# Routing rows to pages taken from a counter in a two-stage attention kernel: page sums inside the first stage, pages cleared in its first units

## The chip, the core and the metric

The kernel runs on one core of one Trainium2 chip. The metric is the device time of one execution in microseconds (us). Its engines are TensorE (PE in the profile, PEld for its weight loads), VectorE (DVE), ScalarE (ACT), GpSimd (POOL) and SyncE (SP); SP, ACT and POOL also issue DMA transfers, which one set of 16 DMA engines carries out.

## The reference

```python
x = L0_attn_x                                        # 8 x 1024 x 256
x = _layernorm(x + _L0_attn_ref(x, Wq, Wk, Wv, Wo))  # 16 heads, window of 64 keys
x = _layernorm(x + _L0_ffn_ref(x, ...))

def _fff(x, node_w, node_b, w1, b1, w2, b2):         # once each for q, k, v
    cur = 0
    for _ in range(4):                               # 15 nodes choose one of 16 leaves
        score = einsum('nd,nd->n', xf, node_w[cur]) + node_b[cur]
        cur = 2 * cur + 1 + (score >= 0)
    leaf = cur - 15
    hidden = relu(xf @ w1[leaf] + b1[leaf])          # 256 -> 64
    return hidden @ w2[leaf] + b2[leaf]              # 64 -> 256
q, k, v = three such nets on the same x
return softmax(q @ k.T / 16) @ v
```

## The kernel before

The program is two blocks, one after the other. Between them every engine meets the others in a barrier (L161).

**Block 1, `window_attention`.** It goes over batches b of 1024 rows, each in two units (g = 0 and 1, eight heads each) of 64 steps (8 heads x 8 query tiles). Each step multiplies on TensorE (L740, L744), applies Relu on ACT (L850) and takes a maximum on VectorE (L1018). Between the steps lie jobs at fixed places (`JOBS`, `START`): q, k, d make the query, key and difference parts of the next unit, O the output projection of batch b-1, R and K the routing of earlier batches. SP copies the parts into stacks, head by head (`load_stack`, L427, six transfers a head): head h of the next unit is issued when this unit's head h has been used. Job q0 of a unit (ACT, L825) overwrites the parts; before it ACT waits for all eight stacks of that unit.

Routing of batch r: scores of the nodes, the tree (`sel`, a one-hot over 16 leaves for each row and net), and job K in unit (r+2, 0), which counts on TensorE how many earlier rows of the batch chose the same leaf. VectorE adds the leaf's next free row (`next_row`, which begins at `STRIDE * leaf`, a region of 8448 rows for each leaf), picks the row's own leaf (L985, L987, L989), and GpSimd scatters the normalised rows into `sorted_x` in DRAM with 24 indirect transfers a batch (`scatter`, L156), except for the last batch, whose scatters stand in block 2. The loop ends with unit (B+1, 0).

**Block 2, `leaf_attention`.** SP loads the weights of the first net, then clears with zeros what follows each leaf's last row (`clear_end`, L1288, 16 transfers a net, and 3 spare tiles, L1338). VectorE turns the counts into tables (L1683 to L1708): which leaf each tile of 256 rows belongs to, and where it starts. ACT and VectorE split the weights in two parts (L1551, L1668). Then 141 tiles (47 for each net) are loaded from `sorted_x` (SP, L1356), transposed (PE, L1437), multiplied by their leaf's weights and stored into `sorted_y` (ACT, L1608), one L1759 on VectorE for each tile. During tiles 0 to 19 SP also loads the weights of net 1, during 20 to 51 it clears for nets 1 and 2, from 52 on it loads the weights of net 2. During tiles 40 to 47 VectorE works out where each row's result lies (`places`, L1731 to L1735). GpSimd gathers the results back (L1391). After the tiles ACT and VectorE split the first batch's values (`val_part`), and 64 steps of the second attention follow; each step's normalisation on VectorE (L1795) waits for GpSimd's `rstd` (L1420), which stands behind GpSimd's gathers.

Of the kernel before, what the change touches and what calls it, by code (L numbers as in the profile page):

```python
# [39 lines left out]
STRIDE = B * S + TILE  # L40
SPARE = LEAVES * STRIDE
IN_ROWS = SPARE + TILE
OUT_ROWS = N_TILES * TILE
THRESHOLDS = B * S // TILE
TREE = 8
PICK = 3
SETUP = 4
# [26 lines left out]
TREE_AT, SCATTER_AT, SCATTER_EVERY = 27, 60, 4  # L74
# [58 lines left out]
class Shared:  # L133

    def __init__(self, nc, ctx):
# [7 lines left out]
        self.start_row = sb("start_row", [P, NETS, LEAVES])  # L143
        self.threshold = sb("threshold", [P, THRESHOLDS])
        self.tile_no = sb("tile_no", [1, TAB])
        self.next_row = [sb(f"next_row{i}", [P, NCOL]) for i in (0, 1)]
        self.slot_f = sb("slot_f", [P, B, QT * NETS])
        self.slot = sb("slot", [P, B, QT * NETS], mybir.dt.int32)
        self.sel = sb("sel", [P, B, (QT + 1) * NETS, LEAVES], BF16)
# [10 lines left out]
def window_attention(nc, x, w_q, w_k, w_v, w_o, nets, x1, keep):  # L160
    with ExitStack() as ctx:  # L161
# [11 lines left out]
        start_row, threshold, tile_no = keep.start_row, keep.threshold, keep.tile_no  # L173
        next_row, slot_f, slot, sel = keep.next_row, keep.slot_f, keep.slot, keep.sel
# [49 lines left out]
        row = rest[:, 0:QT * NCOL].rearrange("p (t l) -> p t l", l=LEAVES)  # L224
        earlier = sb("earlier", [P, P], BF16)
# [57 lines left out]
        s_tables = sem("counting_tables")  # L283
# [67 lines left out]

        def scatters(b, g, step):
# [15 lines left out]
        def _(sp):  # L368
# [3 lines left out]
            def unit(b, g):  # L372
# [21 lines left out]
            def residual(b):  # L394
# [4 lines left out]
                sp.dma_start(y[:, (b - 1) % 2], x_tiles(x, b - 1)).then_inc(s_xres, 16)  # L399

# [36 lines left out]
        def _(pool):  # L437
            n = 0

            def const(ins):  # L440
# [45 lines left out]
                                    base=-1, pattern=[[1, P]], channel_multiplier=-1).then_inc(s_nz, 1)  # L486

            def table(i):

                if i < LEAVES:  # L490
                    nc.gpsimd.memset(start_row[:, :, i:i + 1], float(STRIDE * i)).then_inc(s_tables, 1)
                elif i < LEAVES + THRESHOLDS:
                    k = i - LEAVES
                    nc.gpsimd.memset(threshold[:, k:k + 1], float(TILE * k)).then_inc(s_tables, 1)
                elif i < LEAVES + THRESHOLDS + TAB:
                    k = i - LEAVES - THRESHOLDS
                    nc.gpsimd.memset(tile_no[:, k:k + 1], float(k)).then_inc(s_tables, 1)

            def unit(b, g):
                u = 2 * b + g  # L500
                for s in range(STEPS):
# [94 lines left out]
        def _(pe):  # L596
# [8 lines left out]
            def job(b, g, j, kind, i, part):  # L605
# [23 lines left out]
                if kind == "K":  # L629
                    blocks = sel[:, b - 2].rearrange("p (t n) l -> p t (n l)", n=NETS)  # L630
# [165 lines left out]
            batches(unit)  # L796

# [82 lines left out]
        def _(dve):  # L880
# [5 lines left out]
            nc.vector.memset(sel[:, :, QT * NETS:, :], 0.0).then_inc(s_tree, 1)  # L886
# [5 lines left out]
            def job(b, g, j, kind, i):  # L892
# [16 lines left out]
                if kind == "K":  # L909
                    r = b - 2  # L910
                    known = next_row[(r - 1) % 2][:] if r else start_row[:].rearrange("p n l -> p (n l)")
                    dve.wait_ge(s_tables, LEAVES)
                    wait(dve, s_parts, before(PROJ, b, g, j))
                    nc.vector.tensor_tensor(row.rearrange("p (t n) l -> p t (n l)", n=NETS),
                                            p_job[:, 0:QT * NCOL].rearrange("p (t k) -> p t k", t=QT),
                                            known.unsqueeze(1).to_broadcast([P, QT, NCOL]), ALU.add).then_inc(s_pick, 1)
# [88 lines left out]
            def unit(b, g):  # L1005
                cur = 0 <= b < B
                u = 2 * b + g
                if u == 0:
                    nodes_low()
# [849 lines left out]
```

## Time and profile before

| | |
|---|---|
| device time, median of 3 runs | 2202.19 us (2201.46 to 2204.79) |
| the profiled execution | 2191.09 us, its span 2189.3 us |
| PE busy | 1936.6 us, 88% |
| VectorE busy | 1609.1 us, 73% |
| ACT busy | 1349.4 us, 62% |
| GpSimd busy | 909.2 us, 42% |
| mean granted clock of TensorE | 0.954 |

The profile is one execution. A busy share is an average over the two blocks, which have different limits; so the places around the change are read one by one.

### The profile page before, as it was taken

The page shows a single profiled execution, that of the slowest core. Times are in us where ns is not written, and L with a number is a line of the kernel's source. Part 1 is how long each engine was busy: PE and PEld are TensorE (multiplying, and loading weights), DVE is VectorE, ACT ScalarE, POOL GpSimd, SP SyncE. Part 2 cuts the span into 40 slices and gives each one's busy share as a digit, 9 for nine tenths or more (in the row PEclk, how much of TensorE's full clock was granted, in tenths as well). Part 3 has the DMA queues.
Part 4 walks back from the last instruction along what each step waited for, and adds up shares of the span by engine and source line. Part 5 has one row for each costly group of instructions (what it writes and reads, how often), then busy time and mean ns, then how long its engine had stood idle before and what let it go on. Part 6 is the DMA issues. An engine that isn't in the chain of part 4 may idle for free. (4 is left out here: it accounts for less than half of the span.)

```text
span 2189.3 us, 44618 instructions
## 1 busy us (share of the span) xinstructions
PE 1936.6 (88%) x14349; PEld 1541.7 (70%) x14349; DVE 1609.1 (73%) x4187; ACT 1349.4 (62%) x2511; POOL 909.2 (42%) x1400
## 2 busy tenths in 40 slices
PE   3999999999999999999999850777889589999997
PEld 2567767676676676676676740766778579999997
DVE  2687887977878868869879435697979367777775
ACT  2688887887787777878777502564757244444442
POOL 4432443564455645645654345000020655555511
PEclk8999999999999999999999755999999899999999
DMA  3556645655656476466546129998777333333311
GB/s 65 109 74 97 113 66 106 112 103 117 111 94 130 90 125 119 86 135 101 100 105 118 54 77 289 329 333 257 258 263 235 111 93 95 97 95 96 95 40 39
DMA packets 194337, 280.94 MB, mean 128 GB/s; under 512 B 46989, under 2 KB 107450, under 8 KB 194106
## 3 DMA queue, kind: packets, MB, share of 16 engines
q1 hardware_dynamic: 144362, 172.14, 37.9%
q0 software_dynamic: 29440, 68.98, 10.8%
q10 hardware_dynamic: 20304, 36.97, 4.5%
q8 instruction: 117, 1.92, 0.4%
q14 instruction: 114, 0.93, 0.1%
HBM read 104.16 MB, written 92.27 MB: 90 GB/s over the span
## 5 line engine op out<-in xcount | busy, mean ns | idle before, releaser
L1018 DVE CUSTOM_DVE_ANT_0 above<-p_half,above 128x512 f32<-128x512 f32 x1024 | 684.3, 683 | 196.6 <-ACT above L850 147.2
L850 ACT ACTIVATE above<-p_diff 128x512 f32<-128x512 f32 x1024 | 603.4, 606 | 204.2 <-PE p_diff L740 178.8
L740 PE MATMUL p_diff<-d_stack,q_stack 96*128 96x512 bf16 x1024 | 392.5, 386 | 19.7 <-DMA d_stack<-d_parts 13.7
L744 PE MATMUL p_half<-k_stack,q_stack 96*128 96x512 bf16 x1024 | 386.7, 380 | 11.0 <-DVE row_max L1018 8.9
L1391 POOL DMA_INDIRECT raw<-sorted_y,place x192 | 205.6, 1071 | 387.3 <-DMA sorted_y<-y_tile 332.1
L789 PEld LDWEIGHTS p_pv<-v_win,w_win 128*128 128x128 f32 x2048 | 298.7, 194 | 43.0 <-ACT w_win L875 3.8
L789 PE MATMUL p_pv<-v_win,w_win 128*128 128x34 f32 x2048 | 286.2, 265 | 1.0 <-ACT w_win L875 1.0
L156 POOL DMA_INDIRECT sorted_x<-y,slot x192 | 201.9, 1051 | 86.6 <-issue 49.0
L1647 ACT ACTIVATE pt_hi<-p_one 128x512 fp32r<-128x512 f32 x128 | 69.7, 596 | 247.1 <-PE p_one L1518 247.1
L740 PEld LDWEIGHTS p_diff<-d_stack,q_stack 96*128 96x128 bf16 x1024 | 138.5, 136 | 74.9 <-issue 31.3
L869 ACT ACTIVATE w_win<-p_win 128x512 f32<-128x512 f32 x256 | 154.4, 603 | 40.3 <-PE p_win L765 35.3
L580 POOL TENSOR_TENSOR att<-total,inv 128x128 f32<-128x128 f32 x128 | 49.4, 403 | 274.9 <-DVE inv L1057 225.7
L1427 PE MATMUL p_out<-val_hi,pt_hi 128*128 128x256 f32 x512 | 149.9, 293 | 0.7 <-DVE sum L1825 0.7
L1427 PE MATMUL p_out<-val_hi,pt_lo 128*128 128x256 f32 x512 | 144.6, 282 | 0.0
L1427 PE MATMUL p_out<-val_lo,pt_hi 128*128 128x256 f32 x512 | 144.6, 282 | 0.0
L744 PEld LDWEIGHTS p_half<-k_stack,q_stack 96*128 96x128 bf16 x1024 | 101.6, 100 | 56.8 <-DVE row_max L1018 40.9
L1437 PE MATMUL p_one<-ident,x_tile 128*128 128x128 f32 x564 | 88.8, 282 | 55.5 <-DMA x_tile<-sorted_x 55.0
L875 ACT ACTIVATE w_win<-w_win 128x1024 f32<-128x1024 f32 x128 | 137.7, 1076 | 0.1
L1759 DVE TENSOR_TENSOR y_tile<-p_pair,b 128x512 f32<-128x512 f32 x141 | 97.6, 692 | 37.9 <-DMA sorted_y<-y_tile 24.5
L1805 DVE TENSOR_REDUCE top<-p_pair 128x1 f32<-128x1024 f32 x64 | 78.3, 1223 | 54.9 <-PE p_pair L1427 54.1
L556 POOL DMA_DIRECT2D q_stack<-m_parts x192 | 99.7, 524 | 38.8 <-POOL m_parts L549 35.1
L1741 DVE TENSOR_TENSOR tile_t_lo<-p_one,tile_t_hi 128x512 fp32r<-128x512 f32 x141 | 96.3, 683 | 23.2 <-ACT tile_t_hi L1571 22.8
(222 smaller groups left out, 4970.9 us busy)
## 6 DMA issues: line engine op xcount, KB each, us to landing
x_tile<-sorted_x SPq DMA_DIRECT2D x141, 256.0 KB, 4.4
sorted_y<-y_tile ACTq DMA_DIRECT2D x141, 256.0 KB, 3.9
q_stack<-q_parts SPq DMA_DIRECT2D x256, 96.0 KB, 3.3
k_stack<-k_parts SPq DMA_DIRECT2D x256, 96.0 KB, 4.2
sorted_x<-zeros SPq DMA_DIRECT2D x51, 256.0 KB, 5.3
d_stack<-d_parts SPq DMA_DIRECT2D x256, 48.0 KB, 3.8
v_win<-v_tiles POOLq DMA_DIRECT2D x16, 544.0 KB, 5.0
v_win<-v_tiles POOLq DMA_DIRECT2D x32, 272.0 KB, 6.1
```

The lines of the kernel that those rows point to most:

```text
L156: pool.indirect_dma_start(self.xs[n][:, :], bass.IndirectOffsetOnAxis(ap=where, axis=0), self.y[:, b % 2, t, :], None, bounds_check=IN_ROW ...
L556: pool.dma_start(q_stack[row:row + 1, 2 * i:2 * i + 2, :], m_parts[:, part, :]).then_inc(s_mrow, 16)
L740: nc.tensor.matmul(p_diff[s % 2][:], qs, d_stack[0:SPLIT_ROWS, h, :], start=True, stop=True).then_inc(s_diff, 1)
L744: nc.tensor.matmul(p_half[s % 3][:], qs, k_stack[0:SPLIT_ROWS, h, HALO + S // 2:HALO + S], start=True, stop=True).then_inc(s_half, 1)
L789: ins = nc.tensor.matmul(p_pv[:, 2 * DV * t:2 * DV * t + 2 * DV].rearrange("p (n d) -> p n d", n=2), w_win[:, h % 2, P * t:P * t + P], v_w ...
L850: nc.scalar.activation(above[:, s % 4], p_diff[s % 2][:], ACT.Relu).then_inc(s_above, 1)
L869: nc.scalar.activation(w_win[:, h % 2, 512 * half:512 * half + 512], p_win[:], ACT.Exp, scale=DH ** -0.5).then_inc(s_e1, 1)
L875: nc.scalar.activation(w_win[:, h % 2], w_win[:, h % 2], ACT.Exp).then_inc(s_ww, 1)
L1018: nc.vector.tensor_tensor_reduce(out=above[:, s % 4], in0=p_half[s % 3][:], in1=above[:, s % 4], scale=1.0, scalar=-3.0e38, op0=ALU.add, o ...
L1391: pool.indirect_dma_start(raw[b % 2][:, n, t, :], None, ys[n][:, :], bass.IndirectOffsetOnAxis(ap=where, axis=0), bounds_check=OUT_ROWS - ...
L1427: ins = nc.tensor.matmul(out_, l, r, start=first and n == 0, stop=last and n == 2)
L1759: nc.vector.tensor_tensor(yo[:, j % 3], p_y[j % 2].rearrange("p (t c) -> p t c", t=2), b2[n % 2][:, bass.ds(leaf * C, C)].unsqueeze(1).to_ ...
```

## The change

Rows no longer go to a region for each leaf. A net has one counter of used pages of 256 rows. When a batch's rows overflow the room that a leaf has left in its page, the leaf takes the next pages from the counter. A row's place is then final in block 1, tile i of a net is page i, and block 2 needs no tables of starts, no clearing and no `places`. For it, job K compares ranks with the room left, `place` runs 35 small steps a batch on VectorE over 27 steps of the program, starting where the three slot steps stood, and keeps which leaf owns which page. 36 transfers of 1 MB clear all pages (12 for each net) in block 1, two behind each head's stack load, from the first unit on. Scatters start 14 steps later. The loop ends with unit (B+1, 1), so that the last batch's places are worked out ahead of the barrier. In block 2 the first batch's values are split within the second attention's loop.

```diff
-STRIDE = B * S + TILE
-SPARE = LEAVES * STRIDE
-IN_ROWS = SPARE + TILE
+CLEAR = 8 * P
+CLEARS = 12
+IN_ROWS = CLEARS * CLEAR
-PICK = 3
-SETUP = 4
+PICK = 2
+PLACE = 35
+SETUP = 3
-TREE_AT, SCATTER_AT, SCATTER_EVERY = 27, 60, 4
+TREE_AT, PLACE_AT, SCATTER_AT, SCATTER_EVERY = 27, 56, 74, 4
+PLACE_STEPS = [0, 1, 2] + [3 + k // 2 for k in range(18)] + [13, 14, 15] + [16 + k for k in range(11)]
...
             unit(B + 1, 0)
+            unit(B + 1, 1)
...
                 for h in range(GH):
                     if 0 <= u + 1 < 2 * B:
                         load_stack(b, g, h)
+                    for k in (2 * (QT * u + h), 2 * (QT * u + h) + 1):
+                        if 0 <= k < NETS * CLEARS:
+                            clear(k // CLEARS, k % CLEARS)
...
+            def clear(n, k):
+
+                wait_alone(sp, s_nz, 6)
+                rows = xs[n][CLEAR * k:CLEAR * k + CLEAR, :].rearrange("(p i j) c -> p i (j c)", p=P, j=2)
+                sp.dma_start(rows, zeros[:].unsqueeze(1).to_broadcast([P, CLEAR // P // 2, 2 * C])).then_inc(s_clear, 16)
...
                         pool.wait_ge(s_slot, r + 1)
+                        pool.wait_ge(s_clear, 16 * NETS * CLEARS)
...
                 if kind == "K":
-                    nc.vector.tensor_tensor(row..., p_job..., known..., ALU.add).then_inc(s_pick, 1)
-                    nc.vector.tensor_tensor(next_row[r % 2][:], known, p_job[:, QT * NCOL:(QT + 1) * NCOL],
-                                            ALU.add).then_inc(s_jdone, 1)
+                    nc.vector.tensor_copy(got[:], p_job[:, QT * NCOL:(QT + 1) * NCOL]).then_inc(s_pick, 1)
+                    nc.vector.tensor_tensor(beyond..., ranks, room..., ALU.is_ge).then_inc(s_pick, 1)
+                    nc.vector.tensor_tensor(row..., ranks, into..., ALU.add).then_inc(s_jdone, 1)
...
-                    for lag in (3, 4, 5):
-                        for j, kind, i in jobs(b, g, s, lag):
-                            if kind == "K":
-                                slots(b - 2, lag)
+                    for r, k in placing(b, g, s):
+                        place(r, k)
...
             batches(unit)
+            dve.wait_ge(s_place, PLACE * B)
+            nc.vector.tensor_reduce(page_leaf[:], owner..., mybir.AxisListType.X, ALU.add).then_inc(s_owned, 1)
+            dve.wait_ge(s_lt, 1)
+            nc.vector.tensor_copy(tile_leaf..., p_job[0:1, 0:NETS * TAB])
...
-            for n in range(NETS):
-                sp.dma_start(xs[n][SPARE:SPARE + TILE, :]..., zeros[:]).then_inc(s_spare, 16)
-            sp.wait_ge(s_tab, TAB_ZERO)
-            for q in range(4):
-                for at_row in loaded(mybir.EngineType.SP, zero_at, 4 * q, 4, SPARE - TILE):
-                    clear_end(sp, 0, at_row)
...
-                if 40 <= j < 40 + B:
-                    places(j - 40)
...
-            for half in (0, 1):
-                val_part(0, half)
...
+                if g == 1:
+                    val_part(0, 0)
+                    val_part(0, 1)
```

The order of SP's program in the first unit after the change, where it loads the stacks of the next unit. Before, no row with `zeros` stands in this block.

```order
39 L465 DMA d_stack<-d_parts 48x1x512 x2
40 L437 DMA sorted_x<-zeros 512x1x512 x2
41 L465 DMA q_stack<-q_parts 48x1x1024 x2
42 L465 DMA k_stack<-k_parts 48x1x1024 x2
43 L465 DMA d_stack<-d_parts 48x1x512 x2
44 L437 DMA sorted_x<-zeros 512x1x512 x2
45 L465 DMA q_stack<-q_parts 48x1x1024 x2
```

So two transfers of 1 MB stand between one head's six stack transfers and the next head's.

VectorE's order after job K of batch 2, before the change (`rest` is `row`; L1018 is the maximum of a step):

```order
1507 L914 TENSOR_TENSOR rest<-p_job,next_row 128x384
1508 L917 TENSOR_TENSOR next_row<-next_row,p_job 128x48
1509 L1018 ISA above,row_max<-p_half,above 128x512
1511 L985 TENSOR_TENSOR rest<-rest,sel 128x384
1512 L1018 ISA above,row_max<-p_half,above 128x512
1514 L987 TENSOR_REDUCE slot_f<-rest 128x24
1515 L1018 ISA above,row_max<-p_half,above 128x512
1517 L989 CAST slot<-slot_f 128x24
```

The same place after the change (`go` holds `beyond`, `state` the counters; the maximum is L1142 now):

```order
1576 L954 COPY got<-p_job 128x48
1577 L955 TENSOR_TENSOR go<-p_job,state 128x384
1578 L957 TENSOR_TENSOR rest<-p_job,state 128x384
1581 L1070 TENSOR_TENSOR rest<-rest,sel 128x384
1584 L1072 TENSOR_REDUCE slot_f<-rest 128x24
1587 L1074 TENSOR_TENSOR go<-go,sel 128x384
1591 L1042 TENSOR_TENSOR over<-got,state 128x48
1592 L1044 TENSOR_SCALAR pages<-over 128x48
1602 L1055 TENSOR_TENSOR upto<-pages 128x3x15
1603 L1053 COPY upto<-upto 128x3x2
1636 L1077 TENSOR_TENSOR rest<-go,more 128x384
1640 L1081 TENSOR_REDUCE slot_more<-rest 128x24
```

Three slot steps became 35 steps, which reach over the end of unit (r+2, 0) and 19 steps into unit (r+2, 1), among the output projection's rows.

The first rows of the second attention on VectorE, after the change; before, L1772 (the values' low part) stood ahead of the first of them:

```order
3709 L1814 TENSOR_REDUCE top<-p_pair 128x1
3711 L1810 RECIPROCAL inv_mass<-mass 128x1
3712 L1814 TENSOR_REDUCE top<-p_pair 128x1
3714 L1824 TENSOR_TENSOR pt_lo<-p_one,pt_hi 128x512 x2
3715 L1785 TENSOR_TENSOR val_lo_27266<-raw_27256,val_hi_27264 128x1024 x2
```

The values now come behind the maxima of the first two steps.

## Rows read from the trace of the kernel before

**Rows 1.** The page's engines, and DMA in 40 slices of 54.7 us.

```profile
PE 1936.6 (88%) x14349; PEld 1541.7 (70%) x14349; DVE 1609.1 (73%) x4187; ACT 1349.4 (62%) x2511; POOL 909.2 (42%) x1400
...
DMA  3556645655656476466546129998777333333311
```

**Rows 2.** Windows over the first units: start:end, length, busy times, clock, DMA share, GB/s.

```profile
108.00:148.00 40.00, 39.04 (x308) 25.93 (x308) 33.75 (x106) 35.38 (x64) 10.64 (x70) 1.00 0.79 107
...
170.00:219.00 49.00, 48.25 (x375) 36.47 (x376) 35.01 (x108) 38.81 (x70) 11.12 (x24) 1.00 0.72 108
...
242.00:289.00 47.00, 45.62 (x364) 32.91 (x363) 42.80 (x136) 37.00 (x68) 11.59 (x25) 1.00 0.69 94
```

**Rows 3.** ACT's timeline at job q0 of unit 1; then all ACT `q_parts` by releaser.

```profile
148.31 0.60 ACT L825 ACTIVATE q_parts<-p_job 128x512 bf16<-128x512 f32 x1 [0.72 <-DMA d_stack<-d_parts]
...
  DMA d_stack<-d_parts: 16.9, 9
```

**Rows 4.** Window of block 2 in which zeros are written, POOL alone shown.

```profile
1343.00:1356.00 13.00, 7.63 (x6) 0.50 1.03 400
```

**Rows 5.** VectorE's timeline at job K of batch 2: start, length.

```profile
548.43 0.55 DVE L914 TENSOR_TENSOR rest<-p_job,next_row 128x384 f32<-128x384 f32 x1
548.90 0.19 DVE L917 TENSOR_TENSOR next_row<-next_row,p_job 128x48 f32<-128x48 f32 x1
549.01 0.68 DVE L1018 CUSTOM_DVE_ANT_0 above<-p_half,above 128x512 f32<-128x512 f32 x1
```

**Rows 6.** Windows from there: columns after the length PE, PEld, DVE, ACT, POOL.

```profile
549.00:557.00 8.00, 7.79 (x62) 5.05 (x61) 7.89 (x26) 7.18 (x14) 1.36 (x2) 1.00 0.85 122
557.00:579.50 22.50, 22.50 (x180) 17.55 (x180) 19.80 (x66) 16.67 (x31) 9.79 (x16) 1.00 0.70 108
579.50:594.30 14.80, 13.42 (x107) 8.85 (x106) 14.30 (x44) 11.28 (x21) 7.79 (x11) 1.00 0.70 156
```

**Rows 7.** Timeline around the barrier: end of block 1, start of block 2.

```profile
1270.37 0.69 DVE L940 TENSOR_TENSOR y<-p_job,y 128x512 f32<-128x512 f32 x1 [1.74 <-PE p_job L602]
...
1307.92 0.56 DVE L914 TENSOR_TENSOR rest<-p_job,next_row 128x384 f32<-128x384 f32 x1 [2.14 <-PE p_job L635]
...
1312.87 1.84 POOL L1381 MEMSET w<- 128x1024 f32 x2 [7.92 <-POOLq L161]
...
1319.82 0.20 DVE L1693 TENSOR_TENSOR upto<-n_tiles 128x45 f32<-128x45 f32 x1
...
1321.21 0.18 DVE L1693 TENSOR_TENSOR upto<-upto 128x24 f32<-128x24 f32 x1
```

**Rows 8.** Timeline of block 2 up to the first tile.

```profile
1315.24 1.83 SPq L1284 DMA_DIRECT2D w<-in_L_ffn_q_w  x2
...
1355.87 0.47 ACT L1580 ACTIVATE w_tile<-w 128x320 fp32r x1 [4.88 <-issue]
...
1360.97 1.09 PE L1437 MATMUL p_one<-ident,x_tile 128*128 128x128 f32 x4 [53.09 <-DMA x_tile<-sorted_x]
...
1364.74 0.56 PE L1449 MATMUL p_pair<-ones_r,w_tile 128*64 128x256 f32 x1
```

**Rows 9.** Windows with L1759 alone (one a tile): length, busy (tiles), clock, DMA; then L1731's starts.

```profile
1364.74:1420.20 55.46, 13.84 (x20) 0.93 1.03 323
...
1420.20:1469.40 49.20, 14.53 (x21) 1.00 0.95 341
...
1540.00:1600.00 60.00, 19.37 (x28) 1.00 0.76 246
...
L1731 DVE TENSOR_TENSOR row<-sel,shift x8: 548/548/557, 1469.4 to 1492.8; 128x384 f32<-128x384 bf16 x8
```

**Rows 10.** Timeline at the start of the second attention.

```profile
1705.10 1.01 POOL L1391 DMA_INDIRECT raw<-sorted_y,place  x1 [79.29 <-DMA sorted_y<-y_tile]
...
1752.11 1.01 POOL L1391 DMA_INDIRECT raw<-sorted_y,place  x1 [0.31 <-issue]
...
1754.11 0.41 DVE L1795 TENSOR_SCALAR sum<-sum,mean_var,rstd 128x256 f32<-128x256 f32 x1 [13.34 <-POOL rstd L1420]
```

More of the change, by code:

```diff
@@ L172, in window_attention @@
         ident, neg_half, y = keep.ident, keep.neg_half, keep.y
-        start_row, threshold, tile_no = keep.start_row, keep.threshold, keep.tile_no
-        next_row, slot_f, slot, sel = keep.next_row, keep.slot_f, keep.slot, keep.sel
+        slot, tile_leaf, xs = keep.slot, keep.tile_leaf, keep.xs
         ones = sb("ones", [P, 1])
@@ L224, in window_attention @@
         row = rest[:, 0:QT * NCOL].rearrange("p (t l) -> p t l", l=LEAVES)
+        sel = sb("sel", [P, (QT + 1) * NETS, LEAVES], BF16)
+        slot_f = sb("slot_f", [P, QT * NETS])
+        slot_more = sb("slot_more", [P, QT * NETS])
+        state = sb("state", [P, 7, NCOL])
+        count, cap, room, base, into, owner = (state[:, i] for i in range(6))
+        used = state[:, 6, 0:NETS]
+        got = sb("got", [P, NCOL])
+        over = sb("over", [P, NCOL])
+        pages = sb("pages", [P, NETS, LEAVES])
+        upto = [sb(f"upto{i}", [P, NETS, LEAVES]) for i in (0, 1)]
+        first = sb("first", [P, NETS, LEAVES])
+        fresh = sb("fresh", [P, NCOL])
+        more = sb("more", [P, NCOL])
+        step_a = sb("step_a", [P, NCOL])
+        step_b = sb("step_b", [P, NCOL])
+        leaf_id = sb("leaf_id", [P, NETS, LEAVES])
+        page_no = sb("page_no", [P, 1])
+        page_leaf = sb("page_leaf", [P, NETS])
+        zeros = sb("zeros", [P, 2 * C])
+        beyond = go[:].rearrange("p t k -> p (t k)")
         earlier = sb("earlier", [P, P], BF16)
@@ L350, in route_job, with placing @@
             return (r + 1, 1, JOBS[1].index(f"R{i}")) if i < 3 else (r + 2, 0, JOBS[0].index("R3"))
+        def placing(b, g, step):
+            for r in range(B):
+                now = STEPS * (2 * b + g - 2 * (r + 2)) + step - PLACE_AT
+                for k in range(PLACE):
+                    if PLACE_STEPS[k] == now:
+                        yield r, k
         def scatters(b, g, step):
@@ L486, in _ @@
                                     base=-1, pattern=[[1, P]], channel_multiplier=-1).then_inc(s_nz, 1)
+            nc.gpsimd.memset(zeros[:], 0.0).then_inc(s_nz, 1)
             def table(i):
                 if i < LEAVES:
[L491 to L497, printed above, removed]
+                    nc.gpsimd.memset(leaf_id[:, :, i:i + 1], float(i)).then_inc(s_leaf_id, 1)
             def unit(b, g):
@@ L796, in _ @@
             batches(unit)
+            pe.wait_ge(s_owned, 1)
+            for n in range(NETS):
+                ins = nc.tensor.transpose(p_job[0:1, TAB * n:TAB * n + TAB], page_leaf[0:TAB, n:n + 1],
+                                          ident[0:TAB, 0:TAB])
+            ins.then_inc(s_lt, 1)
         @block.scalar
@@ L956, in decide @@
                 dve.wait_ge(s_tree, 1 + TREE * r)
+                wait(dve, s_place, PLACE * r)
                 nc.vector.tensor_tensor(
@@ L1194, in leaf_attention @@
         s_blo = [sem(f"bias_lo{n}") for n in range(NETS)]
-        s_pstep = sem("place_step")
-        s_place = sem("places")
-        s_tab = sem("table_step")
         s_scat = [sem(f"last_batch_scattered{n}") for n in range(NETS)]
-        s_spare = sem("spare_tile_cleared")
-        s_zero = [sem(f"leaf_ends_cleared{n}") for n in range(NETS)]
         s_xl = [sem(f"x_tile_loaded{i}") for i in range(X_TILES)]
@@ L1237, in leaf_attention @@
         block = ctx.enter_context(nc.Block())
-        TAB_ZERO = 2
-        TAB_NET = [TAB_ZERO + 10 + 8 * (n + 1) for n in range(NETS)]
         def batch_rows(t, b):
@@ L1381, in _ @@
                 nc.gpsimd.memset(w1[i][:, :, 4, :].bitcast(F32), 0.0).then_inc(s_set, 1)
-            nc.gpsimd.memset(zeros[:], 0.0).then_inc(s_set, 1)
             nc.gpsimd.memset(neg_half[:], -0.5).then_inc(s_set, 1)
@@ L1687, in _ @@
-            step(nc.vector.tensor_reduce(n_tiles[:].rearrange("p n l -> p (n l)"), above[:],
-                                         mybir.AxisListType.X, ALU.add))
-            have = n_tiles
-            for i, by in enumerate((1, 2, 4, 8)):
-                to = upto[i % 2]
-                step(nc.vector.tensor_copy(to[:, :, 0:by], have[:, :, 0:by]))
-                step(nc.vector.tensor_tensor(to[:, :, by:], have[:, :, by:], have[:, :, 0:LEAVES - by], ALU.add))
-                have = to
@@ L1789, in _ @@
                     qk_part(0, early_job(j))
-            for half in (0, 1):
-                val_part(0, half)
             def normalise(g):
```

238 lines of the change are left out of this document (120 added, 118 removed).

## The prediction

> **What bounds the kernel now.** I read the page's engine table first, then the windows of the stretches that the diff touches, then the timelines there. TensorE is busy 88% of the span and VectorE 73% [rows 1]: the first is the bound of most stretches, but an engine with a quarter of its time free may still be full where work is added. So the places count, not the shares. The same line of the page shows DMA at half to two thirds in block 1 (slices 2 to 23), full at the start of block 2, and nearly idle in the second attention.
>
> In the first two units, where the clears go, TensorE is busy 39 of 40 us and 48 of 49, and the DMA engines are busy 0.79 and 0.72 of the time at only 107 GB/s [rows 2]: the stack transfers are many small pieces, and cost engine time, not bytes. ACT's job q0 waited 0.72 us for `d_stack` there, and all such waits in the kernel are 16.9 us in nine [rows 3]. So the stack copies land just when the next unit's parts must be overwritten; that chain has no slack at all, and stands beside TensorE as a second bound.
>
> Around VectorE's added steps, VectorE itself is the bound: busy 7.89 of 8 us, then 19.80 of 22.5 and 14.30 of 14.8 [rows 6].
>
> **The clears.** What one costs is read where zeros are written now: 400 GB/s at a DMA share of 1.03 [rows 4]. A clear of 1.05 MB is then 2.6 us of all 16 engines. With two behind each head's stacks, and the first head's ahead of the window, 14 clears, 14.7 MB, fall among the stacks of head 1 to 7 in each of the first two units, and 4 in the third. They go by the same queue as the stacks, so the next head's copies stand behind them, and q0 behind those. In engine time: unit 0 has 0.79 x 40 = 31.6, and 14 x 2.62 x 1.03 = 37.8 is added; together 69.4, at the full share of 1.03 it takes 67.4 us where there were 40: +27. Unit 1: 0.72 x 49 = 35.3, with 37.8 it is 73.1, or 71 us for 49: +22. Unit 2: 0.69 x 47 = 32.4 and 10.8 make 43.2, or 42 us, within its 47; I take +2 (0 to 4) for lumps. Sum **+51**.
>
> The other bound goes by bytes: if the engines write zeros while small pieces wait for their answers, unit 0 moves 4.3 and 14.7 MB, at 400 GB/s 47.5 us, +7; unit 1 moves 5.3 and 14.7 MB, 50 us for 49, +1. Sum +8. Between +8 and +51 I take the upper, since a share is counted as time in which an engine has a transfer, and where two queues are busy together in block 2 the share of 1.03 gives only 323 GB/s [rows 9] against 400 for zeros alone: mixing did not add up there. Above it: 400 GB/s came from plain tiles of the same source, and 10% worse with lumps would be +62.
>
> A rule speaks on this. The Trainium skill, page "DMA: Bandwidth & Descriptors", section "Two DMAs through the same engine are not ordered", says that descriptors of one ring start in order but are pipelined; by it small copies and zeros could overlap, and the sum would lie near the +8 end. The trace has no two such kinds on one queue. The same page's section "Specifications" gives a fabric ceiling of 435 GB/s; at that figure the 19 MB of unit 0 would want 44 us, so even then more than the 40 there are.
>
> **Placing on VectorE.** K0 used to be one add over 384 columns (548.43 to 548.90, 0.47 from start to start) and one over 48 (0.11 more) [rows 5], then three slot steps. Now there are, beyond those: one compare of 384 (0.47), two products of 384 (0.94), one more reduction of 384 (0.46) and small steps: 18 in pairs at two a step, and 11 singles. The second of two dependent small steps starts 0.23 after the first (six steps from 1319.82 to 1321.21) [rows 7], an independent one costs 0.11. A pair is 0.11 + 0.25 = 0.36, nine pairs 3.2; eleven singles 1.3; the addition of slots 0.1. Sum 6.5 us a batch. Idle in the 45 us from there are 0.11 + 2.7 + 0.5 = 3.3 us [rows 6]. If all idle time were usable, 3.2 is left; if none, 6.5. I take the middle, 4.7, as idle time there is in bits behind ACT and TensorE. For batches 0 to 5 in the loop that is **+28** (19 to 39). TensorE goes behind VectorE here, since the maxima and the output projection's adds release its buffers. The scatters start 14 steps later; they are moved past GpSimd's later steps, which have gaps, and SP's reload of y waits a while longer, which I cost at 0: it is needed a unit later. With that cover gone it would be some us each.
>
> **The boundary.** The barrier ended at 1312.87, and GpSimd had then waited 7.92 us in its own queue's L161 [rows 7], behind the last scatters; K0 of batch 7 was at 1307.92 and three slot steps took it to about 1310. Now batch 6's placing stands in the tail, where VectorE had 1.74 us of idle ahead of a projection row [rows 7] and similar gaps: +4.7 like the others, K0 at 1312.6. Behind it come 35 steps in a chain: five wide ones at 0.55 (2.8), 30 small at 0.23 (6.9), the three reads of K0 (1.1), then a reduction, three transposes on TensorE, a cast and the barrier (2.2): 13.0, so the barrier ends at 1325.6 for 1312.87, 12.7 later. SP's weight loads start at 1315.24 now and some 12.4 later then (one memset less ahead). But the first layer (1364.74) waited for an x tile behind the clears: TensorE idled 53.09 us up to 1360.97, while ACT had the leaf's weights at 1355.87 [rows 8]. With clears and tables gone x tiles come at once, and the weights are last: 1355.87 + 12.4 = 1368.3, first layer at 1370, **+5** (3 to 8). The removed table steps (L1683 to L1708) lay beside the weight loads; taking them away gives nothing more.
>
> **The tiles.** A free-running tile takes 60 / 28 = 2.14 us (1540 to 1600) [rows 9]. While SP cleared for nets 1 and 2, 21 tiles took 49.2 us at a DMA share of 0.95, 2.34 each: 0.2 x 21 = -4. `places`: eight L1731 from 1469.4 to 1492.8 are 3.34 a tile, 1.2 too much eight times: -10. In tiles 0 to 19 the net's weights share the engines (20 tiles in 55.46 us, share 1.03), 12.6 over the free rate; six x tiles and six weight transfers are now loaded while ACT still splits the first weights, so some of it goes: -4 (0 to -8). Sum **-18** (-10 to -24).
>
> **Values split later.** VectorE's first L1795 waited 13.34 us for `rstd` until 1754.11, and GpSimd was at its 36 gathers from 1705.10 to 1752.11, 1.31 us apart [rows 10]. TensorE may begin its first steps some us sooner, but all of them end at that wait: **0**, up to -2. No cost either: the values are needed behind it.
>
> **Sum.** 51 + 28 + 5 - 18 = +66. The profiled execution took 2191.09 us, so 2257 for one like it; it lies 11 us under the median of the three runs, 2202.19, to which I add the same: **2268 us**. That term by term would be 2245 to 2285 with this mechanism.
>
> **The rivals.**
> - *Clears overlap the stacks* (chance 0.20). For it: 107 GB/s at a share of 0.79 leaves bytes free [rows 2]; against it: the 323 GB/s above. Clears then cost 8 to 25, I say 15: 15 + 28 + 5 - 18 = +30, 2232. This is where the skill's pipelining rule leads.
> - *Placing hides* (0.10). VectorE's idle time suffices through the maxima's buffers; placing costs 8 in all: 51 + 8 + 5 - 18 = +46, 2248.
> - *Faster* (0.08). Stack copies keep ahead of the clears, block 1 stays TensorE's, and only 5 - 18 = -13 is left: 2189. The point from which it decides is q0: `d_stack` must land no later than at 148 us, for it had no slack [rows 3].
> - *The queue is blocked for others too* (0.07). Row-maximum and window transfers of GpSimd's queue also stand behind a saturated DMA, ACT and VectorE are late within the steps: +20 to +30 more, 2290 to 2300.
>
> **How the numbers follow.** The main case has 0.55. The range is to hold 8 in 10: it goes down to the lower part of the first rival (8 for clears, 19 for placing, -18, +5: +14, 2216) and up to 62 + 39 + 8 - 18 = +91, cut to 2292. A measurement of this kernel tells about 0.2% (4.4 us) from no change. Faster 0.08, the third rival; same 0.02; slower 0.90.
>
> **What would show it.** In the profile after: ACT idle some 20 us ahead of `q_parts` released by `d_stack` in units 1 and 2, with a DMA share of 1.0 from 108 us on; if those units are as long as before, the clears' term is wrong. In six later even units the 45 us behind K0 should have VectorE at 95% or more, and be 4 to 5 us longer; if it has the same length, placing hid. The first layer should stand 1370 - 1325.6 = 44 us behind the barrier, for 52 now; tiles 20 to 50 at 2.14 us; L1795's counterpart still released by `rstd`. Most dangerous is the clears' term, the largest, which rests on shares being additive.

## The result, and the profile after

The changed kernel takes 2283.8 us (median of 9 runs, 2281.58 to 2292.41) against 2197.96 us (10 runs of the kernel before beside it): ratio 1.0397, 95% interval 1.0378 to 1.0416. It is 86 us slower, where +66 was forecast. Its profiled execution has a span of 2284.3 us, 95.0 more than that of before. The profiled execution of before (2191.09 us) lay some 7 us under the median and that of the changed kernel (2286.09 us) 2 us above its own, so 95 and 86 are the same difference seen by two measures.

The page after, the lines that answer to [rows 1]:

```profile
PE 1964.1 (86%) x14352; PEld 1559.5 (68%) x14352; DVE 1630.4 (71%) x4391; ACT 1353.2 (59%) x2511; POOL 897.7 (39%) x1320
...
DMA  3696985755575656646655612897977433333311
```

VectorE has 204 instructions more and only 21 us more busy time; that it is *less* busy by share tells nothing, since the span grew. DMA is near full in slices 3 to 5, where it was half full.

**Where the 95 us went.** Five marks split the span: the first maximum (a step's row maximum on VectorE), the first of unit 4 (the 257th), the last maximum, the first tile's `y_tile` (the addition that ends a tile), the last tile's. Units are counted from 0. The first and last maxima are in the groups of that line (L1018 before, L1142 after; minimum, median and maximum ns, then first and last start):

```profile
L1018 DVE CUSTOM_DVE_ANT_0 above<-p_half,above x1024: 621/690/693, 49.7 to 1228.4; 128x512 f32<-128x512 f32 x171
```

```profile
L1142 DVE CUSTOM_DVE_ANT_0 above<-p_half,above x1024: 622/690/694, 50.6 to 1335.8; 128x512 f32<-128x512 f32 x171
```

| stretch | before | after | change | forecast |
|---|---|---|---|---|
| units 0 to 3 (clears) | 49.7 to 329.2 | 50.6 to 411.0 | +81 | +51 |
| units 4 to 15 (placing) | to 1228.4 | to 1335.8 | +26 | +28 |
| to the first tile's `y_tile` | to 1372.0 | to 1483.6 | +4 | +5 |
| 141 tiles | to 1701.0 | to 1795.0 | -18 | -18 |
| second attention | to the end | to the end | +1 | 0 |

The missing 0.9 us lies ahead of the first mark. Four terms came out within 3 us. The clears were 30 us too small, and this is nearly the whole error. Unit by unit, units 1, 2 and 3 are 42.5, 32.5 and 5.9 us longer, each by the clears among the copies issued in the unit before it. These are single executions: with the same clears, the profile of experiment 5 has 40.0, 30.9 and 1.0.

**Clears.** ACT's job q0 of unit 1, in the timeline after; in [rows 3] it started at 148.31 after 0.72 us:

```profile
187.27 0.60 ACT L864 ACTIVATE q_parts<-p_job 128x512 bf16<-128x512 f32 x1 [33.11 <-DMA d_stack<-d_parts]
```

That is 39.0 us later, with 14 clears ahead of it. The windows after, two within that stretch and one behind it (length, five engines' busy time, clock, DMA share, GB/s), against 0.79 and 107 GB/s in [rows 2]:

```profile
125.00:135.00 10.00, 8.68 (x73) 5.33 (x70) 8.49 (x27) 8.36 (x15) 2.19 (x5) 1.00 0.99 257
165.00:175.00 10.00, 0.00 (x0) 0.00 (x0) 0.00 (x0) 0.00 (x0) 0.00 (x0) 0.50 0.98 257
189.00:212.00 23.00, 22.67 (x158) 15.15 (x156) 18.13 (x53) 19.32 (x37) 14.22 (x22) 0.93 0.13 47
```

The DMA engines are full, every compute engine stands still from 165 to 175 us, and right behind it DMA idles at 0.13. TensorE's granted clock fell to 0.50 (1.2 GHz) while it stood, and is 0.93 on average behind. Unit 1 is 42.5 us longer, 3.5 more than the 39.0 by which q0 is late; how much of that is the clock was not separated.

SP's timeline shows where the stack copies go. Before, one head, then the step to the last head:

```profile
113.20 1.20 SPq L427 DMA_DIRECT2D q_stack<-q_parts  x2
114.45 1.24 SPq L427 DMA_DIRECT2D k_stack<-k_parts  x2
115.72 1.48 SPq L427 DMA_DIRECT2D d_stack<-d_parts  x2
117.35 1.21 SPq L427 DMA_DIRECT2D q_stack<-q_parts  x2
...
137.51 1.53 SPq L427 DMA_DIRECT2D d_stack<-d_parts  x2
141.78 1.20 SPq L427 DMA_DIRECT2D q_stack<-q_parts  x2
```

After:

```profile
135.68 2.79 SPq L465 DMA_DIRECT2D q_stack<-q_parts  x2
138.51 3.37 SPq L465 DMA_DIRECT2D k_stack<-k_parts  x2
141.92 2.42 SPq L465 DMA_DIRECT2D d_stack<-d_parts  x2
144.43 2.50 SPq L437 DMA_DIRECT2D sorted_x<-zeros  x2
147.09 2.63 SPq L465 DMA_DIRECT2D q_stack<-q_parts  x2
149.76 2.66 SPq L465 DMA_DIRECT2D k_stack<-k_parts  x2
152.46 1.93 SPq L465 DMA_DIRECT2D d_stack<-d_parts  x2
154.49 1.25 SPq L437 DMA_DIRECT2D sorted_x<-zeros  x2
155.89 1.33 SPq L465 DMA_DIRECT2D q_stack<-q_parts  x1
```

Before, a head's six copies took 4.15 us here, and 4.4 on average from 113.20 to 134.99; SP issued one each 0.6 us. After, two heads take 155.89 - 135.68 = 20.2 us, 10.1 each; two clears at the 2.62 us of [rows 4] are 5.2 of it, and 4.9 are left for the six copies. SP's issue of a copy now lasts 1.0 to 1.8 us. So the stack copies keep all of the time that they took alone and some 0.5 us a head more, and the zeros come on top. From head to head that is 5.7 us more, 40 for seven heads, and 39.0 came out since SP had stood idle before from 139.0 to 141.8 us, ahead of the last head's copies: a slack of 2.7 us.

That zeros and copies go one after the other can be read from the DMA rate itself. This is 160 to 185 us in 40 slices, in which no compute engine does anything and only SP's queue moves bytes:

```profile
GB/s 406 390 315 134 98 95 102 100 82 102 352 393 403 396 400 396 387 393 302 118 105 95 102 90 89 92 216 395 396 403 400 406 403 393 377 187 102 98 105 93
```

It changes between the 400 GB/s of zeros alone and the 100 GB/s of copies alone (107 in [rows 2]), some 5 us each, and no stretch in which both move side by side lies between.

**Placing.** Count K0 and what follows in VectorE's timeline after. (The K0 shown ahead as batch 2's is that of the second batch, number 1, and here it is the same one.)

```profile
636.65 0.20 DVE L954 COPY got<-p_job 128x48 f32<-128x48 f32 x1
636.77 0.55 DVE L955 TENSOR_TENSOR go<-p_job,state 128x384 bf16<-128x384 f32 x1
637.23 0.55 DVE L957 TENSOR_TENSOR rest<-p_job,state 128x384 f32<-128x384 f32 x1
637.70 0.68 DVE L1142 CUSTOM_DVE_ANT_0 above<-p_half,above 128x512 f32<-128x512 f32 x1
...
640.46 0.35 DVE L1074 TENSOR_TENSOR go<-go,sel 128x384 bf16<-128x384 bf16 x1
```

The window that answers to the three of [rows 6] (45.3 us together, VectorE busy 41.98):

```profile
637.30:686.30 49.00, 44.42 (x346) 31.39 (x346) 47.68 (x167) 35.56 (x63) 15.33 (x24) 1.00 0.72 110
```

It is 3.7 us longer and holds 5.7 us more of VectorE's work. TensorE does the same 346 matmuls as before from 549.0 to 594.3, and VectorE is busy 97%.

**The barrier and the first tile.** VectorE, then GpSimd, then TensorE in their timelines after, against [rows 7, 8]:

```profile
1422.86 0.55 DVE L955 TENSOR_TENSOR go<-p_job,state 128x384 bf16<-128x384 f32 x1
...
1433.85 0.20 DVE L1203 TENSOR_REDUCE page_leaf<-state 128x3 f32<-128x48 f32 x1
1434.54 0.30 DVE L1206 CAST tile_leaf<-p_job 1x144 int32<-1x144 f32 x1 [0.49 <-PE p_job L833]
...
1435.11 1.84 POOL L1460 MEMSET w<- 128x1024 f32 x2 [10.24 <-POOLq L157]
...
1477.53 0.45 PE L1526 MATMUL p_pair<-ones_r,w_tile 128*64 128x256 f32 x1 [8.06 <-DVE tile_t_lo L1754]
```

From K0 to the barrier are 12.2 us (13.0 forecast), and from the barrier to the first layer 42.4 (44 forecast, 51.9 before). K0 itself came 87.1 us behind the last maximum, for 79.6 before: 7.5 later, where 4.7 was forecast.

**Tiles and values.** Windows with L1772 alone (tiles 20 to 39, then 40 to 47), against [rows 9]; then the first normalisation, against [rows 10]:

```profile
1526.80:1574.00 47.20, 13.84 (x20) 0.96 0.71 234
1574.00:1591.70 17.70, 5.56 (x9) 1.00 0.67 207
```

```profile
1847.61 0.41 DVE L1804 TENSOR_SCALAR sum<-sum,mean_var,rstd 128x256 f32<-128x256 f32 x1 [19.69 <-POOL rstd L1497]
```

The eight tiles of `places` take 17.7 us where they took 27.1. By the starts of `y_tile`, tiles 0 to 19 are 5.1 us shorter, 20 to 39 0.9, 40 to 47 9.4 and 48 to 51 2.7; the others are as before. The normalisation still waits for `rstd`, 52.6 us behind the last tile's `y_tile` (53.1 before); VectorE only came to this wait sooner, and waits longer.

### The profile page after: what moved, and what is told of

Read it like the earlier page. It is cut to its first block and busy times, and to the rows that moved or that the text cites. A ratio compares the mean times of both kernels' runs of the same rounds, so it can differ in the third digit from the quotient of the medians.

```text
span 2284.3 us, 44541 instructions
## 1 busy us (share of the span) xinstructions
PE 1964.1 (86%) x14352; PEld 1559.5 (68%) x14352; DVE 1630.4 (71%) x4391; ACT 1353.2 (59%) x2511; POOL 897.7 (39%) x1320
## 5 line engine op out<-in xcount | busy, mean ns | idle before, releaser
L1142 DVE CUSTOM_DVE_ANT_0 above<-p_half,above 128x512 f32<-128x512 f32 x1024 | 686.2, 683 | 190.9 <-ACT above L889 147.6
L1469 POOL DMA_INDIRECT raw<-sorted_y,slot x192 | 203.5, 1060 | 364.3 <-DMA sorted_y<-y_tile 309.2
L152 POOL DMA_INDIRECT sorted_x<-y,slot x192 | 197.3, 1027 | 101.8 <-DVE slot L1112 50.3
L791 PE MATMUL p_win<-outside,ident_b 128*128 128x512 bf16 x256 | 100.7, 393 | 74.7 <-ACT w_win L908 73.1
L1772 DVE TENSOR_TENSOR y_tile<-p_pair,b 128x512 f32<-128x512 f32 x141 | 97.6, 692 | 32.7 <-DMA sorted_y<-y_tile 19.7
```

Of the source, the lines that this page charges most:

```text
L152: pool.indirect_dma_start(self.xs[n][:, :], bass.IndirectOffsetOnAxis(ap=where, axis=0), self.y[:, b % 2, t, :], None, bounds_check=IN_ROW ...
L791: nc.tensor.matmul(p_win[:].rearrange("p (i j) -> p i j", j=WIN), ident_b[:], outside[:].unsqueeze(1).to_broadcast([P, NBLK // 2, WIN]), s ...
L1142: nc.vector.tensor_tensor_reduce(out=above[:, s % 4], in0=p_half[s % 3][:], in1=above[:, s % 4], scale=1.0, scalar=-3.0e38, op0=ALU.add, o ...
L1469: pool.indirect_dma_start(raw[b % 2][:, n, t, :], None, ys[n][:, :], bass.IndirectOffsetOnAxis(ap=where, axis=0), bounds_check=OUT_ROWS - ...
```

## Experiments

Each is compared with the kernel before on the same chip. The lengths of stretches are between the same marks as in the table above.

**1. The clears behind the last head.**

```diff
+GAP = {-1: 8, 0: 8, 1: 5, 2: 8, 3: 7}
...
                 for h in range(GH):
                     if 0 <= u + 1 < 2 * B:
                         load_stack(b, g, h)
-                    for k in (2 * (QT * u + h), 2 * (QT * u + h) + 1):
-                        if 0 <= k < NETS * CLEARS:
-                            clear(k // CLEARS, k % CLEARS)
+                n, done = GAP.get(u, 0), sum(v for w, v in GAP.items() if w < u)
+                for k in range(done, done + n):
+                    clear(k // CLEARS, k % CLEARS)
```

> The changed kernel, but its 36 clears stand behind the last head's stack copies of a unit instead of between the heads: 8, 8, 5, 8 and 7 in the five first streams, where the trace of before shows the DMA engines idle (share 0.01 from 148 to 170 us). Theory (the clears cost time only because they lie in one queue ahead of stack copies that have no slack before job q0): nearly all of the 82 us that the first three units lost comes back, and lengths of units 0 to 3 are within 3 us of before; 2204 to 2216 us. Rival (1 MB of zeros costs its 2.6 us wherever it lies, since other transfers wait for it): 2260 or more.

2205.5 us against 2196.1, ratio 1.0063 (1.0043 to 1.0084). Units 0 to 3 are 3.3 us longer than before, where they were 81 longer. Windows of this kernel:

```profile
150.00:170.00 20.00, 19.43 (x149) 13.40 (x147) 15.78 (x46) 16.49 (x31) 12.19 (x19) 1.00 1.03 383
170.00:214.00 44.00, 42.98 (x352) 31.34 (x350) 33.98 (x106) 38.24 (x70) 13.44 (x27) 1.00 0.74 107
```

Eight clears, some 8 MB, now pass in one unit while TensorE is busy 19.4 of 20 us. Nearly all that the clears cost was their place in time; units 4 to 15 are +26 here too, which is the placing alone.

**2. One clear behind each head.**

```diff
-                    for k in (2 * (QT * u + h), 2 * (QT * u + h) + 1):
-                        if 0 <= k < NETS * CLEARS:
-                            clear(k // CLEARS, k % CLEARS)
+                    k = QT * u + h
+                    if 0 <= k < NETS * CLEARS:
+                        clear(k // CLEARS, k % CLEARS)
```

> The changed kernel with one clear behind each head's stacks instead of two, so over 4.5 units instead of 2.25. Theory (in each stream the stack copies' engine time and the clears' add, and there is no slack to hide any): units 0 to 3 are longer by 15, 10, 9 and 9 us, 43 in all instead of 82, 2245 us (2235 to 2255). Rival (each clear costs the same 2.3 us wherever between stacks it stands): 82 us again, 2284. Rival (one clear a head fits into gaps): 2205.

2267.3 us, ratio 1.0326 (1.0302 to 1.0351): outside what the theory and both rivals gave. ACT's q0 in its timeline:

```profile
167.66 0.60 ACT L864 ACTIVATE q_parts<-p_job 128x512 bf16<-128x512 f32 x1 [19.75 <-DMA d_stack<-d_parts]
```

19.4 us later than before for 7 clears, beside 39.0 for 14: 2.8 us a clear, with 7 as with 14. From head to head are 7.4 us with one clear, 10.1 with two, 4.4 with none. Units 1 to 4 are 23, 17, 14 and 13 us longer, 67 together, where my additive engine time gave 43. Elapsed time adds, with nothing free below it but the 2.7 us of slack; the 21% that the share of 0.79 seemed to leave was not there.

**3 and 4. The clears on other queues.** At the same steps in both, two each four steps from step 53 of unit 0 on, issued by ACT in the one and by GpSimd in the other; SP issues none:

```diff
...
+                    for p in range(NETS * CLEARS // 2):
+                        if STEPS * u + s == STEPS * (p // GH) + 53 + 4 * (p % GH):
+                            clear(2 * p // CLEARS, 2 * p % CLEARS)
+                            clear((2 * p + 1) // CLEARS, (2 * p + 1) % CLEARS)
```

> The changed kernel, its clears at about the same times and in the same pairs (two each four steps, from step 53 of unit 0 on), but issued by ACT on ACT's own queue, so that no stack copy stands behind a clear in its queue. Theory of the prediction (engine time adds, whichever queue): q0 of units 1 and 2 waits as long, 2284 us or a little less. Rival (what costs is the place in the queue: with two queues the engines take turns by packets, stack packets of 250 ns against zeros of 80 ns, so stacks keep three quarters of the engines and the clears fall behind into the idle stretch): the first units lose 13 to 20 us each instead of 42 and 32, 2235 us (2225 to 2250).

> The changed kernel with the same pairs of clears at the same times as in the run on ACT's queue (two each four steps from step 53 of unit 0 on), now issued by GpSimd on its own queue, since ACT itself had stood some 5 us at a time issuing them. Theory (the elapsed time of zeros and stack copies adds on the DMA engines, whichever queue they come from): units 1 and 2 are 30 us longer each again, 2275 to 2290. Rival (the place in SP's queue is what costs; with two queues the stack copies keep their share and zeros fall behind into the idle stretch): units 1 and 2 are 13 to 20 us longer, 2235 to 2250.

On ACT's queue 2280.7 us, ratio 1.0385 (1.0357 to 1.0413), units 0 to 3 +77. It can't decide: the stack copies' wait at q0 fell to 6.9 us, but ACT itself stood, as its waits from 120 to 230 us show (us in total, times, longest):

```profile
ACT above L881 <- issue: 14.2, 4, 5.0
ACT w_win L915 <- issue: 13.6, 5, 5.4
...
ACT q_parts L855 <- DMA d_stack<-d_parts: 6.9, 1, 6.9
```

On GpSimd's queue 2277.1 us, ratio 1.0360 (1.0338 to 1.0382), units 0 to 3 +74. All waits in the same stretch, and its DMA issues from 110 to 185 us (KB, median us to landing):

```profile
PEld p_win L793 <- DMA q_stack<-m_parts: 20.3, 2, 10.3
...
ACT q_parts L866 <- DMA d_stack<-d_parts: 16.4, 1, 16.4
```

```profile
sorted_x<-zeros POOLq DMA_DIRECT2D x16, 1024.0 KB, 22.2
q_stack<-q_parts SPq DMA_DIRECT2D x16, 96.0 KB, 9.0
```

The zeros do fall behind (22.2 us to landing, for 5.7 in the same stretch of the changed kernel). But the copies are slowed as well, though no clear stands in their queue: 9.0 us to landing, for 2.9 before and 6.7 in the changed kernel. What is not lost at q0 is lost where TensorE waits for `m_parts`' copies, which stand in GpSimd's queue behind the clears. The sum is nearly the same. Neither run is a clean test of the queue, since each delayed other work of its engine; a queue that carries clears alone was not tried. The Trainium skill, page "DMA: Bandwidth & Descriptors", section "Issuing engines are not separate DMA queues", says that transfers end up on the same 16 engines whoever issued them. Both runs agree with it: +77 and +74 us, for +81 from SP's queue.

**5. Placing cut to the old three steps.** The compare, the copy of the counts and 32 steps are left out; `row` gets its two additions of before, and the cast is of a constant row number, so each row goes to the row of its own number and all tiles use the first leaf:

```diff
...
-PLACE = 35
+PLACE = 3
...
-                    nc.vector.tensor_copy(slot[:, r, :], slot_f[:]).then_inc(s_slot, 1)
+                    nc.vector.tensor_scalar(slot[:, r, :], own_row[:], float(S * r), None, ALU.add).then_inc(s_place, 1)
```

> The changed kernel with 32 of the 35 placing steps and the compare left out: only the three slot steps and K0's two additions of before are left, and each row goes to its own number's row, so all tiles use the first leaf. Clears, late scatters and the second block are as in the changed kernel. Theory (VectorE is full there, each batch loses 4.3 us to its added steps, and the last batch's chain of steps stands ahead of the barrier): block 1's main loop ends 24 us sooner (20 to 27), the barrier another 10 us sooner, of which all reaches the first tile: 2249 us (2240 to 2258). Rival (what block 1 loses behind the clears is the later scatters and not VectorE's steps): 2270 to 2284.

2245.6 us, ratio 1.0238 (1.0212 to 1.0265), in the range of the theory. Units 4 to 15 are 2.5 us longer than before and not 25.6. So within the units the later scatters, which this kernel keeps, cost at most those 2.5 us. But the theory's second part failed: the barrier was to come 10 us sooner, and the first tile follows the last maximum after 142.2 us instead of 147.8, 5.6 sooner. That the total fits is partly luck, as units 0 to 3 (+72.4 for +81) and the tiles (306.3 us for 311.4) were shorter too. GpSimd's timeline shows why:

```profile
1389.86 1.06 POOL L153 DMA_INDIRECT sorted_x<-y,slot  x1 [0.30 <-issue]
1399.08 1.84 POOL L1403 MEMSET w<- 128x1024 f32 x2 [8.17 <-POOLq L158]
```

VectorE's last row, the cast of `tile_leaf`, ended at 1391.95, but the barrier ended at 1399.08, 8.2 us behind GpSimd's last scatter; before, it ended 7.9 us behind it [rows 7]. The last scatter ended 3.0 us ahead of K0 before, and ends 2.2 us behind it here. So the later scatters do hold up the barrier, by some 5 us; in the changed kernel this is hidden, as VectorE's chain takes longer still (the barrier ends 10.2 us behind the last scatter).

**6. The tiles' old work put back** (into spare buffers, on top of experiment 1):

```diff
+                if 20 <= j < 20 + 2 * LEAVES:
...
+                    sp.dma_start(spare[0][TILE * (j - 20):TILE * (j - 19), :]..., zeros2[:]).then_inc(s_spare, 16)
...
+                if 40 <= j < 40 + B:
+                    places(j - 40)
```

> The version with the clears behind the last head's stacks, and in the second block the work that the change took out of the tiles put back on idle buffers: 32 clears of 256 rows on SP in tiles 20 to 51 (into spare memory) and eight times the four steps of the places on VectorE in tiles 40 to 47. Theory (these were the cost of the tiles): tiles 20 to 51 take 12 to 16 us longer, 4 of it in tiles 20 to 39 and 10 in tiles 40 to 47; 2218 us (2214 to 2222). Rival (what made the tiles faster is the six tiles and six weight transfers that are loaded ahead): within 3 us of the same kernel without the added work, 2206.

2221.5 us, ratio 1.0124 (1.0099 to 1.0148) for 1.0063 without. Tiles 20 to 39 take 49.2 us for 46.5, tiles 40 to 47 take 27.8 for 17.2: +2.7 and +10.6, where the expectation had 4 and 10. The 10.6 is clear. The 2.7 is not: in the profiles of the other experiments, none of which has these clears, tiles 20 to 39 take 46.5 to 48.3 us. All 141 tiles are 16.4 us longer than in experiment 1, some 4 of them in stretches where nothing was added. Tiles 0 to 19 hold none of the added work: they took 48.3 us before, 43.2 in the changed kernel.

**7. Values split first again** (the two `val_part` calls put back ahead of the loop, on top of experiment 1).

> The version with the clears behind the last head's stacks, and the first batch's values split ahead of the second attention's loop, as before the change. Theory (all first steps end at VectorE's wait for GpSimd's rstd, which stands behind the gathers): the same within 2 us, 2206. Rival (the later split saves TensorE's wait at the start): 2210 to 2215.

2207.6 us, ratio 1.0033 (1.0014 to 1.0051), for 1.0063 (1.0043 to 1.0084) with the late split. The intervals touch; if there is a difference, the late split is the slower one. In the traces of experiments 1 and 7 the first normalisation stands 52.6 us behind the last tile with either order; this is experiment 7's:

```profile
1770.37 0.41 DVE L1808 TENSOR_SCALAR sum<-sum,mean_var,rstd 128x256 f32<-128x256 f32 x1 [13.08 <-POOL rstd L1498]
```

**8 and 9. Page sums on GpSimd or on VectorE.** Both have the clears behind the last head (the second with one fewer at the start and one more at the end), and both do the 11 steps that only the next batch needs from step 27 of the odd unit on. In the first GpSimd does the page sums, in the second VectorE (which is otherwise as experiment 10):

```diff
+UPDATE_AT = 35
+PLACE_STEPS = [0, 1, 2, 13, 14, 15, 16]
+COUNT_STEPS = [1 + k // 2 for k in range(22)]
+UPDATE_STEPS = [UPDATE_AT + k for k in range(11)]
...
+                    for r, k in placing(b, g, s, COUNT_STEPS):
+                        count_step(r, k)
```

> The version with the clears behind the last head's stacks (8, 8, 5, 8, 7), and VectorE's placing made shorter where VectorE is full: the page sums (18 of the 35 steps, 22 as plain operations) run on GpSimd, and the 11 steps that only the next batch needs run on VectorE from step 27 of the odd unit on, where it is busy 0.7 to 0.8. On VectorE stay two wide products, two reductions and three small ones. Theory (VectorE's own time there is the cost): block 1 loses 1 to 2.5 us a batch instead of 4.1, 6 to 15 us in all instead of 25; 2187 to 2197 us, faster than the kernel before by 0 to 9 us. Rival (GpSimd's steps are now late for the values that others wait for, or the two engines slow each other): 2206 or more.

> The same, but the page sums of all batches stay on VectorE (22 plain steps, two a program step), so that only the 11 steps for the next batch are moved to where VectorE is idle. Theory (VectorE's time between K0 and step 32 of the odd unit is the cost, 0.11 to 0.12 us a small step): per batch 2.5 to 3 us more than with the sums on GpSimd, six times, 15 to 18 us: 2206 us (2202 to 2210). Rival (the two engines share what the sums cost, or small steps fit into gaps): within 5 us of the version on GpSimd, 2192 to 2195.

With GpSimd 2194.8 us, ratio 0.9991 (0.9977 to 1.0005); units 4 to 15 are +8.2 instead of +26. With VectorE 2210.3 us, ratio 1.0076 (1.0050 to 1.0102), units 4 to 15 +26.1. So moving 11 steps to a stretch where VectorE is partly idle brought nothing that shows beside four more page steps (22 plain ones for 18), while taking the sums off VectorE brought 18 us. The cleanest pair is the second of these against experiment 10, which differs from it only in who does the sums of all batches but the last: 2210.3 and 2191.5 us on the same chip.

**10. The best version: the last batch's sums on VectorE.**

```diff
-GAP = {-1: 8, 0: 8, 1: 5, 2: 8, 3: 7}
+GAP = {-1: 7, 0: 8, 1: 5, 2: 8, 3: 8}
...
+                        if r < B - 1:
+                            count_step(pool, nc.gpsimd, r, k)
...
+                if r == B - 1 and k < 7:
+                    return
```

> The version with page sums on GpSimd, with three things changed: the last batch's page sums run on VectorE (on GpSimd they took 7.5 us of a chain in which everything waits, on VectorE 4.1 in the changed kernel), the last batch's seven steps that only a next batch would need are left out, and the clears stand 7, 8, 5, 8, 8. Theory (from the last batch's count to the barrier every step is on the path): the second block starts 4 to 6 us sooner than in that version, 2190 us (2187 to 2193), 0.1 to 0.5% faster than the kernel before. Rival (the barrier waits for the scatters of the batch before anyway): the same as that version, 2195.

2191.5 us against 2194.4, ratio 0.9986 (0.9971 to 1.0001). From K0 to the barrier are 10.7 us, for 15.8 in experiment 8, where VectorE waited for GpSimd's last sum:

```profile
1336.97 0.56 DVE L1090 TENSOR_TENSOR rest<-go,more 128x384 f32<-128x384 bf16 x1 [7.13 <-POOL more L570]
```

Those 5.1 us fit the theory (4 to 6). The first tile stands 145.8 us behind the last maximum, for 149.7: 3.9 us sooner, a distance that differs by as much between kernels that are the same there (146.1 in experiment 1, 149.0 in 7). In time of the whole kernel experiments 8 and 10 can't be told apart. By the ratios (1.0397 less 0.9986, of some 2195 us) it is 90 us faster than the changed kernel, and level with the kernel before to within the measurement; a gain of 3 us is not proved.

## Why the prediction was right, and where it was not

The direction, the order of the terms and four of five sizes held. That the total stayed in the range (2216 to 2292) owes something to luck: the clears cost 81 us, 19 above the 62 that were the range's own upper end for them, and the 95 us between the profiles exceed the +91 of that end. It held as the other terms came out at their middle.

- **The clears, the failed size.** The step was "In engine time: unit 0 has 0.79 x 40 = 31.6, and 14 x 2.62 x 1.03 = 37.8 is added; together 69.4, at the full share of 1.03 it takes 67.4 us". It took the unused 0.21 of the share as room. The runs show none: 7 clears delayed q0 by 19.4 us and 14 by 39.0, 2.8 us each, and the DMA rate changes between that of zeros and that of copies. Without that room the sum would have been 14 x 2.62 = 37 for unit 0, 37 for unit 1 and 10 for unit 2: 84, against 81 measured here and 72 with the same clears in experiment 5. Part by part it fits less well (42.5, 32.5 and 5.9), so the closeness of 84 and 81 is no proof of its own. "No slack at all" was nearly so: 2.7 us. A stream that ends just as it is needed must be costed by its elapsed time and not by its busy share. Why the copies can't use the rest of the engines was not tried.
- **Overlap** (the first rival, +15) is out: it was 66 us too low. The Trainium skill, page "DMA: Bandwidth & Descriptors", section "Two DMAs through the same engine are not ordered", says that descriptors of one queue start in order but are pipelined. No overlap of copies and zeros shows here, neither in the time nor in the DMA rate, which goes from 400 to 100 GB/s and back. The rivals "Placing hides" (8 us in all, 25.6 measured) and "Faster" are out as well.
- **The mechanism** is shown: with the clears in the idle stretch 78 of the 81 us come back (experiment 1). The rival of a blocked GpSimd queue hardly came about in the changed kernel (TensorE waited for `m_parts`' copies for 1.7 us at most from 108 to 250 us); it did when the clears were issued there (experiment 4).
- **Placing**, 28 forecast, 25.6 measured, and 23 of it vanish with the steps (experiment 5). Per batch it is 4.3 us; the estimate of 4.7, with about half of the idle time used, was near.
- **The boundary**, +5 forecast, +4.2 measured: K0 is 7.5 us later and not 4.7, the chain of 12.2 us on VectorE moves the barrier by 7.3 more, 9.5 come back between the barrier and the first layer, where the clears are missing, and 1.1 in the first tile. The errors of 2 to 3 us in the parts cancelled.
- **Tiles**, -18 forecast, -17.6 measured. Experiment 6 confirms `places` (10.6 for 10); for the clears (4 forecast) tiles 20 to 39 and 48 to 51 became 3.6 us shorter, which experiment 6 could not confirm. The rest lies in tiles 0 to 19 (5.1 us less), and that this is the head start was not tested by itself.
- **Values and later scatters**, 0 each: in time both held within what the runs resolve. But the later scatters are not free: they hold the barrier as soon as VectorE's chain gets short (experiment 5).

## What to carry to other kernels

Work that is only bytes goes where the queue of its engine *and* the DMA engines are idle at that time: the same 36 clears cost 81 us among copies with a deadline, and 3 us behind them. A DMA share under 1 is no room when the copies run as fast as they are issued and the last one is awaited; ask what elapsed time a transfer adds to the last landing. And before adding small steps to an engine, read its idle time over just the stretch they fall in: VectorE was busy 73% of the kernel and 93% there, and each batch paid 4.3 us for some 6 us of added work. When such a chain is made shorter, look for what ends just before it: in experiment 5 the scatters took its place.

## What the runs showed of the hardware

- A 1 MB clear between stack copies delayed the last landing by 2.8 us, at a DMA share of 0.98 to 0.99 and 257 GB/s together, which are stretches of 400 GB/s and of 100 GB/s in turn; SP's own issue of a copy then lasts 1.0 to 1.8 us instead of 0.6. In the trace of before a 2 KB packet of the stack copies takes 248 ns on average (113 to 135 us), one of zeros 84 ns (1343 to 1356 us).
- ACT, issuing the same clears, stood up to 5.4 us at one time, and did no other work in that time (experiment 3).
- GpSimd reached the end of the barrier 7.9 us (before) and 8.2 us (experiment 5) behind the end of its last scatter, whose own row lasts 1.0 us.
- GpSimd did a 128x48 addition in 0.28 us and the next dependent step began 0.35 to 0.42 us after the first (experiment 8); on VectorE 0.21 and 0.24:

```profile
L570 POOL TENSOR_SCALAR part<-over x3: 326/326/332, 1330.1 to 1331.7; 128x48 f32<-128x48 f32 x3
L570 POOL TENSOR_TENSOR pages<-pages,part x3: 283/283/284, 1330.5 to 1332.1; 128x48 f32<-128x48 f32 x3
```
